# Attention scores: one PSUM bank per row group, with the half-heads of both tiles of a pair

**Trace summary.** The page is one execution under the profiler, slowest core; times in us unless marked ns, Lnnn a source line. Parts: engine busy times, 40 slices in busy tenths (PEclk is TensorE's granted clock), DMA queues, the critical chain, the costliest instruction groups (busy, mean ns, idle before and its releaser), DMA issues. The chain is left out here.

```text
span 1526.7 us, 37287 instructions
## 1 busy us (share of the span) xinstructions
PE 1325.7 (87%) x14432; PEld 1008.5 (66%) x14432; DVE 1227.5 (80%) x1686; ACT 1026.6 (67%) x2143; POOL 1106.4 (72%) x1093
## 2 busy tenths in 40 slices
PE   6799999999999999888777777777777969999995
PEld 5788888888888888764333333333334748888884
DVE  4698888889899888877799999999998515666664
ACT  5566666666666666527799999999997124555552
POOL 2788888888888888636499999999997251344441
PEclk9999999999999999999899999999999889999998
DMA  4115121111111110007562300200000062989984
GB/s 134 52 45 137 47 83 47 44 46 39 52 37 45 45 45 24 2 12 168 137 101 44 48 1 1 48 1 2 1 1 1 1 233 87 306 308 306 309 308 140
DMA packets 106875, 133.17 MB, mean 87 GB/s; under 512 B 43275, under 2 KB 97618, under 8 KB 103257
## 3 DMA queue, kind: packets, MB, share of 16 engines
q1 hardware_dynamic: 96872, 61.61, 16.8%
q0 software_dynamic: 9840, 69.36, 12.8%
HBM read 110.47 MB, written 14.49 MB: 82 GB/s over the span
## 5 line engine op out<-in xcount | busy, mean ns | idle before, releaser
L572 POOL TENSOR_TENSOR half<-prob 128x512 f32<-128x512 f32 (+1 forms) x208 | 265.1, 1275 | 82.5 <-ACT prob L612 66.3
L1417 DVE TENSOR_TENSOR state<-ps_u,state 128x1024 f32<-128x1024 f32 x252 | 297.4, 1220 | 7.0 <-POOL state L1280 3.1
L743 DVE TENSOR_REDUCE mx<-ps_s 128x16 fp32r<-128x1024 f32 (+1 forms) x208 | 244.7, 1218 | 37.9 <-PE ps_s L670 37.9
L605 ACT ACTIVATE prob<-ps_s 128x512 f32<-128x512 f32 (+1 forms) x208 | 125.4, 603 | 191.9 <-PE ps_s L682 191.9
L1375 PE MATMUL ps_y<-state,cz 128*32 128x256 f32 x2048 | 247.4, 384 | 1.8 <-DVE zs L1397 1.0
L1375 PEld LDWEIGHTS ps_y<-state,cz 128*32 128x32 f32 x2048 | 109.0, 110 | 105.6 <-issue 29.1
L1357 PE MATMUL ps_u<-x_rows,b_diag 48*128 48x256 bf16 x1024 | 78.2, 272 | 109.4 <-DVE state L1417 105.5
L1296 ACT ACTIVATE ps_a<-A,dt 128x256 f32<-128x256 f32 x378 | 161.0, 467 | 10.7 <-DVE state L1413 10.6
L577 POOL TENSOR_TENSOR quarter<-half 128x256 f32<-128x256 f32 (+1 forms) x208 | 153.8, 739 | 16.3
L1880 POOL DMA_INDIRECT w<-in_we_dram,weight_row x54 | 51.2, 947 | 150.9 <-PE e_ps_y L1941 106.2
L670 PE MATMUL ps_s<-qbd,kT 32*128 32x128 f32 (+1 forms) x3328 | 150.9, 294 | 10.1 <-ACT prob L605 0.9
(11 more groups left out here) (266 smaller groups left out, 3541.4 us busy)
## 6 DMA issues: line engine op xcount, KB each, us to landing
raw<-in_ctxT_dram SPq DMA_DIRECT2D x80, 268.0 KB, 2.8
x_rows<-ssm_x SPq DMA_DIRECT2D x96, 64.0 KB
raw<-in_ctxT_dram SPq DMA_DIRECT2D x16, 261.0 KB, 2.8
b_diag<-blank SPq DMA_DIRECT2D x2, 2048.0 KB, 8.9
slot_rows<-blank SPq DMA_DIRECT2D x1, 3483.0 KB, 16.2
xg<-slot_rows SPq DMA_DIRECT2D x27, 128.0 KB
ssm_x<-xp SPq DMA_DIRECT2D x6, 384.0 KB, 3.4
back<-y_slots SPq DMA_DIRECT2D x8, 256.0 KB, 4.7
```

The source lines that it names most:

```text
L572: pool.tensor_tensor(half[0:rows, :, :], prob[0:rows, g % SLOTS, :, 0:L // 2], prob[0:rows, g % SLOTS, :, L // 2:L], ALU.add).then_inc(hal ...
L605: nc.scalar.activation(prob[0:rows, g % SLOTS, SHIFTED, :], part[:, SHIFTED, :], ACT.Exp)\
L743: nc.vector.tensor_reduce(mx[0:rows, g % 2, :], heads_of(g), AX_X, ALU.max, negate=True)\
L1417: nc.vector.tensor_tensor(h, flat(ps_u[k % 2][:, :, :]), h, ALU.add).then_inc(state_ready, 1)
```

**Old kernel.**

| what | value |
|---|---|
| time, median of 3 runs | 1527.29 us (1524.86 to 1529.64) |
| the profiled execution: its time, its span | 1528.41 us, 1526.7 us |
| busy over the span: PE, DVE, ACT, POOL | 1325.7, 1227.5, 1026.6, 1106.4 us |
| maximum `mx<-ps_s`, 128x1024 | x208, 244.7 us busy, 1218 ns each |
| scores `ps_s<-qbd,kT`, 32 rows x 128 columns | x3328, 150.9 us busy, 294 ns each |
| subtraction `prob<-ps_s,mx`, 128x512 | x208, 133.0 us busy, 681 ns each |
| exponentials, 128x512: from PSUM; in place | x208, 125.4 us, 603 ns; x208, 121.0 us, 643 ns |
| `half<-prob`, `quarter<-half` on POOL | x208, 265.1 us, 1275 ns; x208, 153.8 us, 739 ns |

**Task.**

```python
q = (queries @ Wq + bq).reshape(N, L, H, D)      # N=16, L=64, H=16, D=16
k = (keys @ Wk + bk).reshape(N, S, H, D)         # S=1601
v = (values @ Wv + bv).reshape(N, S, H, D)
sm = jnp.einsum('nlhd,nshd->nlhs', q, k) / math.sqrt(D)
sm = jax.nn.softmax(sm, axis=1)                  # over the 64 queries
attn = jnp.einsum('nlhs,nshd->nlhd', sm, v).reshape(N, L, H * D)
return attn @ Wo + bo
```

**Modification.** Before, tile g of a pair has two banks of its own, and each bank collects heads of two row groups. The matmuls are issued in two turns: in the first, each of the four row groups writes a bank of its own, in the second each writes the bank that its neighbour wrote in the first, and TensorE waits for the end of the first turn in between. After the change bank r (of four) belongs to row group r and holds that group's four heads of both tiles; there is one turn, without the wait in the middle, with the same 16 matmuls. Maximum, shift, subtraction, exponentials and the two sums now take, per step, eight heads of both tiles rather than sixteen heads of one; the probabilities keep their place by tile, so that what is written to them has one more level of stride. The spread queries hold two heads per row group rather than four, with half the mask products' size. In a pair with the tile of 65 rows the longer tile goes first, and all 128 rows are always read.

```diff
-HG = 4
-GR = HG * DH
+GR = HQ * DH
+NG = P // GR
+PH = KD * HQ
...
-        qbd = [sbuf(f"qbd{b}", [P, KD, HG, L]) for b in range(2)]
+        qbd = [sbuf(f"qbd{b}", [P, KD, HQ, L]) for b in range(2)]
...
-        half = sbuf("half", [P, H, L // 2])
+        half = sbuf("half", [P, 2, H // 2, L // 2])
...
-            c, j, pair = q // 4, q // 2 % 2, q % 2
-            return HG * KD * j + HG * c + HQ * pair
+            c, r = q // NG, q % NG
+            return PH * r + HQ * c
+
+        def pair_of(p):
+
+            return slice(2 * p % SLOTS, 2 * p % SLOTS + 2)
+
+        def heads_of(u):
+
+            return slice(H // 2 * (u % 2), H // 2 * (u % 2 + 1))
+
+        def group_heads(r):
+
+            return slice(PH * r, PH * (r + 1))
+
+        def bank(r):
+
+            return ps_s[r // 2][:, r % 2, :].rearrange("p (e h l) -> p e h l", e=2, h=PH)
...
-                    a["qT"][:, j, n * L:(n + 1) * L].unsqueeze(1).broadcast_to([P, HG, L]),
-                    sb["gmask"][:, :].unsqueeze(2).broadcast_to([P, HG, L]), ALU.mult).then_inc(qbd_ready, 1)
+                    a["qT"][:, j, n * L:(n + 1) * L].unsqueeze(1).broadcast_to([P, HQ, L]),
+                    sb["qmask"][:, 0:HQ].unsqueeze(2).broadcast_to([P, HQ, L]), ALU.mult).then_inc(qbd_ready, 1)
...
-                pool.tensor_tensor(half[0:rows, :, :], prob[0:rows, g % SLOTS, :, 0:L // 2],
-                                   prob[0:rows, g % SLOTS, :, L // 2:L], ALU.add).then_inc(half_ready, 1)
+                pool.tensor_tensor(half[:, :, :, :], prob[:, both, heads, 0:L // 2], prob[:, both, heads, L // 2:L], ALU.add)\
+                    .then_inc(half_ready, 1)
...
-                pool.tensor_tensor(quarter[0:rows, g // 2 % 2, g % 2, :, :], half[0:rows, :, 0:L // 4],
-                                   half[0:rows, :, L // 4:L // 2], ALU.add).then_inc(quarter_ready, 1)
+                pool.tensor_tensor(quarter[:, g // 2 % 2, :, heads, :], half[:, :, :, 0:L // 4],
+                                   half[:, :, :, L // 4:L // 2], ALU.add).then_inc(quarter_ready, 1)
...
+            def exponential_shifted(u):
+                p, r = u // 2, 2 * (u % 2) + 1
+                act.wait_ge(shifted, u + 1)
+                if 2 * p >= SLOTS:
+                    act.wait_ge(pv_done, 2 * p - SLOTS + 2)
+                nc.scalar.activation(prob[:, pair_of(p), group_heads(r), :], bank(r), ACT.Exp).then_inc(direct_done, 1)
+
+            def exponential_rest(u):
+                rest = prob[:, pair_of(u // 2), group_heads(2 * (u % 2)), :]
+                act.wait_ge(sub_ready, u + 1)
                 nc.scalar.activation(rest, rest, ACT.Exp).then_inc(exp_ready, 1)
...
-                pair = (2 * p, 2 * p + 1)
+                pair = sorted((2 * p, 2 * p + 1), key=lambda g: -tile(g)[2])
...
-                for turn in range(2):
-                    if turn:
-                        pe.wait_ge(scores_ready, 2 * p + 1)
+                for g in pair:
+                    n, t, rows = tile(g)
                     for c in range(KD):
-                        for g in pair:
-                            n, t, rows = tile(g)
-                            side = (turn + g) % 2
-                            for j in range(P // GR):
-                                r = 2 * j + side
-                                group = slice(HQ * DH * r, HQ * DH * (r + 1))
-                                cols = slice(c * HG * L + side * HQ * L, c * HG * L + (side + 1) * HQ * L)
-                                ins = nc.tensor.matmul(ps_s[g % 2][0:rows, j, cols],
...
-                    ins.then_inc(scores_ready, 1)
...
+                        for r in range(NG):
+                            group = slice(GR * r, GR * (r + 1))
+                            ins = nc.tensor.matmul(bank(r)[0:rows, g % 2, HQ * c:HQ * (c + 1), :].rearrange("p h l -> p (h l)"),
+                                                   kT[n % 2][group, c, t * P:t * P + rows],
+                                                   qbd[n % 2][group, c, :, :].rearrange("p h l -> p (h l)"),
+                                                   start=(g == pair[0] and c == 0), stop=True, skip_group_check=True)
+                ins.then_inc(scores_ready, 1)
+
+            def shift(u):
+
+                pe.wait_ge(max_ready, u + 1)
+                nc.tensor.matmul(ps_s[u % 2][:, 1, :], sb["ident_r"][:, :],
+                                 mx[:, u % 2, 2 * PH:].unsqueeze(2).broadcast_to([P, 2 * PH, L]),
                                  start=False, stop=True, skip_group_check=True).then_inc(shifted, 1)
...
+            def maximum(u):
+
+                dve.wait_ge(scores_ready, u // 2 + 1)
+                nc.vector.tensor_reduce(mx[:, u % 2, :], ps_s[u % 2][:, :, :].rearrange("p r (x l) -> p (r x) l", l=L),
+                                        AX_X, ALU.max, negate=True).then_inc(max_ready, 1)
+
+            def subtract(u):
+
+                p, r = u // 2, 2 * (u % 2)
+                dve.wait_ge(max_ready, u + 1)
+                if 2 * p >= SLOTS:
+                    dve.wait_ge(pv_done, 2 * p - SLOTS + 2)
+                nc.vector.tensor_tensor(prob[:, pair_of(p), group_heads(r), :], bank(r),
+                                        minus_max[:, u % 2, 0:2 * PH].rearrange("p (e h) -> p e h", e=2).unsqueeze(3)
+                                        .broadcast_to([P, 2, PH, L]), ALU.add).then_inc(sub_ready, 1)
```

More of the change, by code:

```diff
@@ L43 @@
 SLOTS = 8
-SHIFTED = slice(8, 16)
 DI, NS, NH, HD = 512, 64, 8, 64
@@ L162, in _ @@
                                             AX_X, ALU.add)
-            for i in range(HG):
-                nc.vector.tensor_reduce(sb["gmask"][:, i:i + 1], sb["hmask"][:, i::HG], AX_X, ALU.add)
             def split_weights(n, name):
@@ L568, in _ @@
                 n, t, rows = tile(g)
+                both, heads = pair_of(g // 2), heads_of(g)
                 pool.wait_ge(exp_ready, g + 1)
@@ L597, in split @@
                 raise_chunk(act, nc, a, n, c)
-            def exponential_shifted(g):
-                n, t, rows = tile(g)
[L601 to L611, removed]
+            def exponential_shifted(u):
[7 more added lines that the diff above has]
+                act.wait_ge(sub_ready, u + 1)
                 nc.scalar.activation(rest, rest, ACT.Exp).then_inc(exp_ready, 1)
@@ L761, in scale_values @@
                 for e in range(2):
-                    nc.vector.reciprocal(rz[:, e, :].rearrange("p (c j h) -> p j c h", c=KD, h=HG),
-                                         z[:, e, :].rearrange("p (j c h) -> p j c h", c=KD, h=HG)).then_inc(z_ready, 1)
+                    nc.vector.reciprocal(rz[:, e, :].rearrange("p (c r h) -> p r c h", c=KD, h=HQ),
+                                         z[:, e, :].rearrange("p (r c h) -> p r c h", c=KD, h=HQ)).then_inc(z_ready, 1)
                 dve.wait_ge(z_ready, Z_STEPS * (p + 1))
@@ L2174, in perceiver_layer @@
               "hmask": sbuf("hmask", [P, HC]), "qmask": sbuf("qmask", [P, KD * HQ]),
-              "gmask": sbuf("gmask", [P, HG]), "ident_r": sbuf("ident_r", [P, P], F32R),
+              "ident_r": sbuf("ident_r", [P, P], F32R),
               "minus_half": sbuf("minus_half", [P, TT]), "blank": sbuf("blank", [P, D + 2])}
```

**Outcome.** The edit saved 1.6% of the run time.

| | before | after |
|---|---|---|
| median | 1527.28 us (1524.86 to 1529.64, 8 runs) | 1502.85 us (1500.29 to 1504.82, 8 runs) |
| ratio to before | | 0.9837, 95% interval 0.9826 to 0.9848 |
| span of the profiled execution | 1526.7 us | 1498.9 us |

The kernel became 24.4 us faster. The attention holds nearly all of it. In the profiled executions, whose spans differ by 27.8 us, the last product of probabilities and values starts at 671.5 us before and at 645.0 us after, 26.5 us earlier; what follows it differs by 1.3 us of some 854.

What follows compares the result with a forecast made beforehand. TensorE was taken to bound the attention (606 of 636 us), with a second loop through GpSimd nearly as tight. The gain, 72 x 0.13 + 32 x 0.28 = 18 us, gave 1509 us, range 1498 to 1521.

Steps and rivals of the forecast that it cites:

- The feared way to a slower kernel: Attention: GpSimd's half and quarter sums each 0.15 us dearer, 31 us in all, giving about 1540 us; slower 0.05.
- A second loop: Attention: from maximum through GpSimd's sums to the maximum two pairs later, nearly as tight as TensorE; gives 0.13 us a pair.

**Why the prediction was right.**

**The cause.** The forecast said that TensorE sets the pace of the attention (606 of 636 us busy) and that each pair's scores lose time to a wait in their middle, 28.8 us over 104 pairs, because two row groups shared each bank in turn. That is what the runs showed. Giving each row group a bank of its own made the wait unnecessary, and TensorE's block of scores (from their first weight load to its next work) went from 1.47 to 1.11 us a pair. With this wait alone put back into the changed kernel the time was 1526.36 us and the block 1.47 us, those of the kernel before (ratio of the times 1.000, 0.999 to 1.001). So the wait, with the loads that it cut in two, is the whole of the 24.4 us.

**The other parts cost nothing and bring nothing.** The forecast took VectorE's and ScalarE's instructions as unchanged and the mask products as off the path. Both were so: the maximum takes 1216 ns (1218 before), and the smaller mask products alone, in the kernel before, gave a ratio of 0.9999 (0.9985 to 1.0012). The feared way to a slower kernel, dearer sums on GpSimd through one more level of stride, did not come: 1277 and 738 ns against 1275 and 739.

**A second loop takes a part of the gain.** The forecast held that not all of TensorE's saving would show, because the loop of maximum, exponential, GpSimd's sums, row sum and the maximum two pairs later was nearly as long. With GpSimd's sums cut to half the heads in both kernels the change was worth 34.4 us (1519.78 to 1485.38) instead of 24.4; the loop costs about 10 us. Where it costs them shows in the steps from one pair's scaled values to the next pair's. In the kernel before, 13 such steps of the steady part take 78.67 us with the full and with the halved sums, so there the loop cost nothing. In the changed kernel they take 75.0 us with the full sums and 73.9 with the halved ones: the loop became the limit through the change.

**Two terms were mis-sized, both too low (18 us forecast, 24.4 measured).** The 18 us were 0.13 us in each of the 72 pairs whose row sum waited for GpSimd's quarter sums, and 0.28 us, the whole wait, in the 32 others. By the steps from row sum to row sum the 72 gave 0.22 us each and the others 0.33.

First, TensorE's saving was put at the wait, 0.28 us a pair; the block became 0.36 us shorter, because the loads, which took 2 x 0.54 us in two pieces, take 0.98 us in one.

Second, and larger, the loop was said to have only one wait for TensorE to give, the maximum's 0.26 us for the scores in two pairs, hence 0.13 us a pair. But the loop passes through TensorE's order a second time: the shift, TensorE's product that adds the negated maximum, stands behind TensorE's products of the next keys, and the first exponential waits for it. The timeline of the kernel before and then that of the changed kernel, from a maximum to GpSimd's next half sum:

```profile
402.40 2.36 DVE L743 TENSOR_REDUCE mx<-ps_s 128x16 fp32r<-128x1024 f32 x2 [0.29 <-PE ps_s L670]
...
404.12 0.38 PE L682 MATMUL ps_s<-mx,ident_r 128*128 128x512 f32 x1
...
404.53 0.60 ACT L605 ACTIVATE prob<-ps_s 128x512 f32<-128x512 f32 x1 [1.80 <-PE ps_s L682]
```

```profile
404.61 2.35 DVE L742 TENSOR_REDUCE mx<-ps_s 128x16 fp32r<-128x1024 f32 x2
...
406.08 0.38 PE L685 MATMUL ps_s<-mx,ident_r 128*128 128x512 f32 x1
...
406.50 0.60 ACT L619 ACTIVATE prob<-ps_s 128x512 f32<-128x512 f32 x1 [1.18 <-PE ps_s L685]
```

The shift starts 1.72 us after the maximum's start before and 1.47 us after the change; the exponential 2.13 and 1.89 us; GpSimd's half sum 4.57 us (402.40 to 406.97) and 4.31 us (404.61 to 408.92). So a turn of the loop gave some 0.29 us at the maximum and 0.26 us at the shift, 0.55 us in two pairs or 0.27 us a pair, about 28 us over 104 pairs, near the 26.5 us by which the stage became shorter. It fits the steps too: two pairs take 12.10 us before (2/13 of 78.67) and 11.54 us after (2/13 of 75.0). The pairs shown are typical: over all pairs from 130 us on, the median wait of the maximum for the scores went from 0.26 us to nothing, and the median time from the maximum's start to the shift's from 1.72 to 1.48 us. In the changed kernel with halved sums, where TensorE sets the pace again, both are back, at 0.39 us and 1.72 us in the pair whose maximum starts at 405.01 us of its span (its shift starts at 406.73). The two parts were read off the timelines; no run changes one without the other.

**What was not tried.** Whether the old layout could drop its wait: two row groups would then write one bank at the same time. The Trainium skill, page "PSUM — Partial Sum Buffer", section "PSUM bank collisions raise a hardware error", says that different row tiles (row groups here) can't use one PSUM bank at the same time, and that it is for software to keep them apart. No run here shows it, since before and after alike each bank has one writing row group at a time.

**What to carry to other kernels.**

On the engine that sets the pace, look for its waits on itself: a layout that gives each of its parallel parts a buffer of its own can remove the wait without removing any work. Before pricing such a saving by a second loop, count every place where that loop queues behind the pacing engine, since each of them moves earlier too. To learn how much of a gain another engine holds back, lighten that engine by the same amount in both kernels and compare the two differences.

**What the runs showed of the hardware that was not expected.**

The wait cost more than its own length: 32 weight loads on 32 rows took 0.98 us in one piece but 0.54 us for each half around the 0.28 us pause, so that the block lost 0.36 us. GpSimd's sums over the slots of two tiles, with one more level of stride and the same runs of 32 and 16 elements, took the same time as over one tile (1277 and 738 ns against 1275 and 739), while mask products of half the size took 400 ns instead of 613, well over half.
